# Scan stage of a state-space block: the multiply by B of one path in four by ScalarE and GpSimd, and the halves of delta*x spread in the other order

## The diff under test

Of the four paths of a group, path 3 is no longer multiplied by B on VectorE: ScalarE copies its delta*x from PSUM to the second half of a 512-column stretch of dxB in SBUF, and GpSimd multiplies it there by B. VectorE multiplies path 2 from PSUM into the first half of the stretch, and the second scan reads its 512 columns from there. TensorE spreads the second half of delta*x ahead of the first one, and waits for other events before it. GpSimd does the multiply of the next group ahead of the multiply by C of this one. After the last group GpSimd takes 512 columns of the multiply by C instead of 256, and VectorE 512 instead of 768.

```diff
--- before.py
+++ after.py
@@ -276,6 +276,8 @@
         parts_of_block = sem("delta_parts_ready")
         spread_x_done = sem("delta_x_spread")
         spread_done = sem("delta_spread")
+        x_copied = sem("last_path_delta_x_copied")
+        side_done = sem("last_path_delta_x_times_B")
         bmul_done = sem("delta_x_times_B")
         decay_done = sem("decays_ready")
         scan_done = sem("halves_scanned")
@@ -359,6 +361,12 @@
         def x_flat(g):
             return x_banks(g).rearrange("p b n -> p (b n)")
 
+        def second_half(g):
+
+            return dxB[g % 2][:, 0:2 * TOKENS]
+
+        LAST_PATH = slice(3 * TOKENS, 4 * TOKENS)
+
 
 
 
@@ -537,13 +545,15 @@
                 def spread_x(g):
 
                     pe.wait_ge(parts_of_block, 1 if g < GROUPS_OF_BLOCK else 2)
-                    for d in range(2):
-                        if g == 0:
+                    for d in (1, 0):
+                        if g == 0 and d == 0:
                             pe.wait_ge(rest_done, 1)
                         elif g == 1:
                             pe.wait_ge(bc_copied, 1)
-                        else:
-                            pe.wait_ge(scan_done, 2 * (g - 2) + d + 1)
+                        elif g >= 2 and d == 0:
+                            pe.wait_ge(scan_done, 2 * (g - 2) + 1)
+                        elif g >= 2:
+                            pe.wait_ge(bmul_done, 2 * (g - 2) + 2)
                         for s, k in enumerate(PATH_OF_SLOT):
                             if k // 2 == d:
                                 mm = spread_rows(x_banks(g), delta_x_parts, g, s, k)
@@ -1045,22 +1055,31 @@
 
                 dve.wait_ge(bc_copied, 1)
                 for g in range(GROUPS):
-                    now = x_flat(g)
-                    for d in range(2):
-                        dve.wait_ge(spread_x_done, 2 * g + d + 1)
-                        half_of = slice(2 * TOKENS * d, 2 * TOKENS * (d + 1))
-                        nc.vector.tensor_tensor(now[:, half_of], now[:, half_of], B_rows[:, half_of],
-                                                ALU.mult).then_inc(bmul_done, 1)
+                    now, second = x_flat(g), second_half(g)
+                    first = slice(0, 2 * TOKENS)
+                    dve.wait_ge(spread_x_done, 2 * g + 2)
+                    nc.vector.tensor_tensor(now[:, first], now[:, first], B_rows[:, first],
+                                            ALU.mult).then_inc(bmul_done, 1)
+                    dve.wait_ge(x_copied, g + 1)
+                    path = slice(2 * TOKENS, 3 * TOKENS)
+                    nc.vector.tensor_tensor(second[:, 0:TOKENS], now[:, path], B_rows[:, path],
+                                            ALU.mult).then_inc(bmul_done, 1)
                     if g >= HELD:
                         dve.wait_ge(y_part, g - HELD + 1)
-                    for d, order in enumerate((slice(0, 2 * TOKENS), slice(4 * TOKENS - 1, 2 * TOKENS - 1, -1))):
-                        dve.wait_ge(bmul_done, 2 * g + d + 1)
-                        dve.wait_ge(decay_done, 2 * g + d + 1)
-                        nc.vector.tensor_tensor_scan(state[g % HELD][:, order], decays[g % 2][:, order], now[:, order],
-                                                     0.0, ALU.mult, ALU.add).then_inc(scan_done, 1)
+                    dve.wait_ge(bmul_done, 2 * g + 1)
+                    dve.wait_ge(decay_done, 2 * g + 1)
+                    nc.vector.tensor_tensor_scan(state[g % HELD][:, first], decays[g % 2][:, first], now[:, first],
+                                                 0.0, ALU.mult, ALU.add).then_inc(scan_done, 1)
+                    dve.wait_ge(bmul_done, 2 * g + 2)
+                    dve.wait_ge(side_done, g + 1)
+                    dve.wait_ge(decay_done, 2 * g + 2)
+                    order = slice(4 * TOKENS - 1, 2 * TOKENS - 1, -1)
+                    nc.vector.tensor_tensor_scan(state[g % HELD][:, order], decays[g % 2][:, order],
+                                                 second[:, 2 * TOKENS - 1::-1], 0.0, ALU.mult,
+                                                 ALU.add).then_inc(scan_done, 1)
 
                 g = GROUPS - 1
-                part = slice(TOKENS, PATHS * TOKENS)
+                part = slice(2 * TOKENS, PATHS * TOKENS)
                 dve.wait_ge(scan_done, 2 * GROUPS)
                 nc.vector.tensor_tensor(state[g % HELD][:, part], state[g % HELD][:, part], C_rows[:, part],
                                         ALU.mult).then_inc(cmul_last, 1)
@@ -1305,6 +1324,16 @@
                 sc.wait_ge(bc_done, 1)
                 nc.scalar.activation(B_rows[:, :], dk_flat, ACT.Copy).then_inc(bc_copied, 1)
                 logarithm(1)
+
+                def copy_last_path(g):
+
+                    sc.wait_ge(spread_x_done, 2 * g + 1)
+                    if g >= 2:
+                        sc.wait_ge(scan_done, 2 * (g - 2) + 2)
+                    nc.scalar.activation(second_half(g)[:, TOKENS:], x_flat(g)[:, LAST_PATH],
+                                         ACT.Copy).then_inc(x_copied, 1)
+
+                copy_last_path(0)
                 high_parts(1)
 
                 def y_columns(first_block, last_block):
@@ -1320,6 +1349,8 @@
                 sc.wait_ge(a_done, 1)
                 sc.wait_ge(reset_done, 1)
                 for g in range(GROUPS):
+                    if g >= 2:
+                        copy_last_path(g)
                     sc.wait_ge(spread_done, g + 1)
                     for d in range(2):
                         if g >= 2:
@@ -1333,6 +1364,7 @@
                                 scale=a_neg[:, PATHS * g + k:PATHS * g + k + 1])
                         ins.then_inc(decay_done, 1)
                     if g == 0:
+                        copy_last_path(1)
                         sc.wait_ge(bc_done, 2)
                         nc.scalar.activation(C_rows[:, :], yb_flat, ACT.Copy).then_inc(bc_copied, 1)
 
@@ -1464,6 +1496,14 @@
                 nc.gpsimd.tensor_copy(ident_r[:, :], ident)
                 nc.gpsimd.tensor_copy(maskk[:, :], consts[:, CONSTS["maskk"]]).then_inc(masks_done, 1)
 
+                def last_path(g):
+
+                    pool.wait_ge(x_copied, g + 1)
+                    side = second_half(g)[:, TOKENS:]
+                    nc.gpsimd.tensor_tensor(side, side, B_rows[:, LAST_PATH], ALU.mult).then_inc(side_done, 1)
+
+                pool.wait_ge(bc_copied, 1)
+                last_path(0)
                 part = DELTA_BLOCKS[1]
                 for n, (whole, parts) in enumerate(((delta, delta_parts), (delta_x, delta_x_parts))):
                     pool.wait_ge(high_done, 3 + n)
@@ -1471,14 +1511,17 @@
                                                   ALU.subtract)
                 ins.then_inc(parts_of_block, 1)
 
+                last_path(1)
                 pool.wait_ge(bc_copied, 2)
                 for g in range(GROUPS):
                     now = state[g % HELD]
+                    if 2 <= g + 1 < GROUPS:
+                        last_path(g + 1)
                     if g < GROUPS - 1:
                         pool.wait_ge(scan_done, 2 * g + 2)
                         nc.gpsimd.tensor_tensor(now[:, :], now[:, :], C_rows[:, :], ALU.mult).then_inc(cmul_done, 1)
                     else:
-                        part = slice(0, TOKENS)
+                        part = slice(0, 2 * TOKENS)
                         pool.wait_ge(scan_done, 2 * g + 1)
                         nc.gpsimd.tensor_tensor(now[:, part], now[:, part], C_rows[:, part],
                                                 ALU.mult).then_inc(cmul_done, 1)
```

## The program it belongs to

```python
def step(h, inp):
    u_t, d_t, B_t, C_t = inp
    dA = jnp.exp(d_t[..., None] * As)
    h = h * dA + (d_t * u_t)[..., None] * B_t[:, :, None, :]
    y = jnp.einsum('bkcn,bkn->bkc', h, C_t)
    return (h, y)
h0 = jnp.zeros(u.shape[1:] + (As.shape[-1],), u.dtype)
_, ys = jax.lax.scan(step, h0, (u, d, Bt, Ct))
ys = jnp.moveaxis(ys, 0, -1)
return ys + Dsk[None, :, :, None] * xs
```

## The kernel as it stood

| what | value |
|---|---|
| time, median of 3 runs | 158.89 us (158.72 to 159.13) |
| time of the profiled execution | 158.98 us |
| its span, on the slowest core (core 2) | 157.2 us |
| spans of all cores | 155.9 to 157.2 us |
| granted TensorE clock, by core | 0.998 to 1.0 |
| busy of the whole span: TensorE, VectorE, ScalarE, GpSimd | 141.9, 92.4, 60.7, 51.7 us |
| busy from 50 to 60 us, in the scan stage: same order | 7.98, 10.00, 4.70, 6.90 us |

### One profiled run, no edit

One profiled execution on the slowest core, in us unless ns is written; L12 is line 12 of the kernel. 1 busy time (PEld: TensorE's weight loads), 2 busy tenths in 40 slices (PEclk: granted clock), 3 DMA queues, 4 the chain that ended last, 5 costly groups with the idle time before them and its releaser, 6 DMA issues.

```text
span 157.2 us, 3651 instructions; the slowest of 8 cores (155.9 to 157.2 us)
## 1 busy us (share of the span) xinstructions
PE 141.9 (90%) x1548; PEld 121.4 (77%) x1548; DVE 92.4 (59%) x202; ACT 60.7 (39%) x138; POOL 51.7 (33%) x55
## 2 busy tenths in 40 slices
PE   7899999798877887899999998899899898999993
PEld 7878689676655665788778877897777798999992
DVE  3548699999999999845245426871743505041111
ACT  3039667663355546001233343014247140362240
POOL 0340906677776677810600020059102103000000
PEclk9999999999999999999999999999999999999999
DMA  6899998999800000000000000000000000000000
GB/s 117 195 239 255 242 298 188 235 211 328 361 5 0 0 0 4 0 4 0 2 4 0 4 0 4 0 2 0 4 0 4 0 0 4 0 0 4 0 0 25
DMA packets 1986, 10.77 MB, mean 69 GB/s; under 512 B 353, under 2 KB 838, under 8 KB 1746
## 3 DMA queue, kind: packets, MB, share of 16 engines
q1 hardware_dynamic: 1970, 10.54, 26.1%
HBM read 10.45 MB, written 0.10 MB: 67 GB/s over the span
## 4 chain that ended last, share of the span: by engine, by line
PE 44%; DVE 7%; issue 5%; ACT 1%; POOL 1%; POOLq 0%; DVEq 0%
PE banks L454 15%; PE banks L686 7%; PE banks L449 6%; PE banks L873 5%; PE banks L724 2%; PE banks L629 2%; PE banks L716 2%; DVE states L1059 1%; PE banks L648 1%; DVE sp_three L1146 1%; PE banks L707 1%; DVE y_s L1143 1%; DVE y_s L1141 1%; PE banks L601 1%; PE banks L656 1%
## 5 line engine op out<-in xcount | busy, mean ns | idle before, releaser
L449 PE MATMUL banks<-warm 128*128 128x128 bf16 x438 | 31.3, 233 | 1.3 <-DVE warm L926 1.0
L449 PEld LDWEIGHTS banks<-warm 128*128 128x128 bf16 x438 | 28.8, 106 | 3.4 <-issue 1.0
L1479 POOL TENSOR_TENSOR states<-states,C_rows 128x1024 f32<-128x1024 f32 x11 | 26.2, 2383 | 11.7 <-DVE states L1059 10.2
L1059 DVE TENSOR_TENSOR_SCAN states<-sp_three,banks 128x512 f32<-128x512 f32 x24 | 27.9, 1203 | 0.3 <-ACT sp_three L1330 0.3
L532 PEld LDWEIGHTS banks<-parts,slot_store 128*128 128x128 f32 x192 | 23.8, 190 | 5.4 <-issue 5.3
L532 PE MATMUL banks<-parts,slot_store 128*128 128x256 f32 x192 | 26.4, 289 | 1.1 <-ACT sp_three L1330 0.8
L1330 ACT ACTIVATE sp_three<-banks,a_neg 128x255 f32<-128x255 f32 x48 | 18.8, 474 | 17.0 <-PE banks L532 17.0
L1124 DVE TENSOR_REDUCE slot_store<-banks 128x2 fp32r<-128x512 f32 (+1 forms) x18 | 9.7, 596 | 9.8 <-PE banks L686 9.8
L1052 DVE TENSOR_TENSOR banks<-banks,B_rows 128x512 f32<-128x512 f32 x24 | 15.3, 687 | 0.0
L454 PE MATMUL banks<-fT,w_up 96*128 96x128 f32 x120 | 14.5, 277 | 0.0
L454 PEld LDWEIGHTS banks<-fT,w_up 96*128 96x128 f32 x120 | 13.8, 192 | 0.3
(11 more groups left out here) (199 smaller groups left out, 195.3 us busy)
## 6 DMA issues: line engine op xcount, KB each, us to landing
w_up<-w_up_dram SPq DMA_DIRECT2D x1, 2880.0 KB, 29.8
w_dn<-w_dn_dram SPq DMA_DIRECT2D x1, 2880.0 KB, 35.8
w_qkv<-w_qkv_dram SPq DMA_DIRECT2D x2, 720.0 KB, 15.3
rows_of<-rows_of_dram SPq DMA_DIRECT2D x1, 770.0 KB, 11.3
w_o<-w_o_dram SPq DMA_DIRECT2D x2, 288.0 KB, 15.6
consts<-consts_dram SPq DMA_DIRECT2D x1, 474.0 KB, 7.3
second<-second_dram SPq DMA_DIRECT2D x1, 459.0 KB, 5.9
xT<-xT_dram SPq DMA_DIRECT2D x1, 192.0 KB, 2.9
```

The lines of the kernel that those rows point to most:

```text
L449: nc.tensor.matmul(where, warm[:, :], warm[:, :], start=True, stop=True, skip_group_check=True)
L1059: nc.vector.tensor_tensor_scan(state[g % HELD][:, order], decays[g % 2][:, order], now[:, order], 0.0, ALU.mult, ALU.add).then_inc(scan_do ...
L1479: nc.gpsimd.tensor_tensor(now[:, :], now[:, :], C_rows[:, :], ALU.mult).then_inc(cmul_done, 1)
```

## Measured

The edit cost 4.9% of the run time.

The kernel became slower: 166.54 us (166.33 to 167.72, 4 runs) against 158.84 us, a ratio of 1.049 (95% interval 1.046 to 1.053). A gain of 3.0 us was forecast; the loss is 7.7 us. The profiled execution took 167.72 us, and its spans by core were 161.8 to 165.7 us (median 162.6 us, before 156.2 us).

The account below looks back on a forecast made before the run. VectorE was taken to bound the scan stage at 3.41 us a group; 0.27 us less in 11 groups gave a 3.0 us gain, from 158.84 us to a forecast of 155.9 us, range 155.2 to 157.4 us.

Parts of the forecast that it names:

- VectorE sets the pace: Scan stage: VectorE, with no idle time named, takes 3.41 us a group, about 41 us over twelve groups.
- 256 columns less on VectorE: VectorE's multiply by B in each group: 0.27 us less, the small multiply about 0.41 us, the group 3.14 us.
- the second scan reads SBUF instead of PSUM: Second scan of each group: keeps its columns, and its new source in SBUF was counted as nothing.
- GpSimd's two multiplies: GpSimd in each group: 2383 ns by C and 738 ns for 256 columns, 3.12 us, nearly fill the period but fit.
- The rival on the slower side: GpSimd's two multiplies take 12% more, 3.50 us, and set the period; time about 159.9 us; slower had chance 0.06.
- Nothing is gained in the first group: First group: VectorE's scans waited 0.28 us for ScalarE's exponentials, so the shorter multiply gains only in 11 groups.
- The closing multiply counts as nothing: VectorE's multiply after the last scan: 256 columns fewer, but TensorE's last sum started well after it; nothing counted.

## Review

### Why the prediction was wrong

The main cause of the loss: the change gave the second scan two sources in SBUF, and such a VectorE instruction and a GpSimd multiply of SBUF tensors did not run at the same time in these traces: the one that came second waited for the whole of the other. The scan grew from 1.20 to 1.98 us, GpSimd's new multiply from 0.74 to 1.66 us, and a group of the scan stage from 3.41 to 3.94 us; the whole stage took 5.9 to 6.0 us longer. With the scan's operand and the small multiply's product put back into PSUM, and ScalarE's copy and both GpSimd multiplies still in place (though nothing reads their product for path 3), the scan took 1.19 us, GpSimd's multiply 0.73 us, a group 3.15 us and the kernel 157.38 us (ratio to before 0.987, 0.979 to 0.995). And where GpSimd ran nothing beside it, in the first group of a kernel without GpSimd's new multiply, the scan from two SBUF sources took 1.20 us: it is the meeting that costs, not the place of the operands.

Why the loop settles at 3.94 us: the scan shows itself started and waits until the multiply by C of the group before is over; GpSimd's next multiply waits until the scan is over; and only then comes the next multiply by C. What was to run side by side has become one chain: 2.33 us (from the start of the multiply by C to the start of GpSimd's new multiply) and 1.61 us (in which the rest of the scan, 1.08 us, and the rest of that multiply, 0.54 us, lie behind each other) make 3.94 us.

The Trainium skill states this on its page "SBUF — State Buffer", section "SBUF: two separate sides": VectorE, in an instruction with two SBUF inputs, and a GpSimd instruction that reads SBUF take a shared port pair as an exclusive lock and not by sharing its bandwidth; the one that starts first has it for its whole instruction, and the other "fully blocks". The trace agrees: the multiply by C kept its 2.37 us with the scan waiting beside it, and the scan ended 1.07 to 1.10 us behind that multiply's end, both with GpSimd's new multiply and without it.

Step by step:

- VectorE sets the pace, with 3.41 us a group: right for the kernel before.
- 256 columns less on VectorE are worth 0.27 us a group, and the small multiply takes 0.41 us: right. It took 406 ns, and with the scan's operand in PSUM a group was 3.15 us, 0.26 us under the old one. The stage then took 37.14 us instead of 39.91 us, 2.77 us less, where 3.0 us had been forecast.
- That the second scan reads SBUF instead of PSUM counts as nothing: this step failed; no reason was given for it. It cost 0.78 us of each scan, nearly three times what the shorter multiply saved, by way of the wait for GpSimd's multiply. The scans of the kernel before gave no warning, since all had one source in PSUM and took 1.20 us while GpSimd's multiply by C, 2.38 us, ran beside them.
- GpSimd's two multiplies are 3.12 us and fit: they fit when each runs at its own duration (a group of 3.15 us with the scan's operand in PSUM); in the changed kernel they filled 3.94 us.
- The rival on the slower side named GpSimd slowed by VectorE's extra SBUF reads, but priced it at 12% and 159.9 us, and slower had a chance of only 0.06. GpSimd's pair took 3.94 us instead of 3.12 us, 26% more, and VectorE was stretched as well.
- Nothing is gained in the first group: right; VectorE waited 0.56 us for ScalarE there, after 0.28 us before.
- The closing multiply counts as nothing: it cost a little. With both sources in SBUF it, too, waited for GpSimd's multiply, and took 1.58 us in place of 0.96 us. From the last scan's end to the norm's statistics that is 3.73 us instead of 3.56 us, on cores with an undisturbed clock.

The sum for such a core: on core 0 the stage, from the first scan's start to the last one's end, took 45.87 us instead of 39.91 us (+5.96 us), and its end 0.17 us more; from the norm's statistics on, it took 88.3 us as before. The median span rose by 6.4 us. The metric rose by 7.7 us because the slowest core counts, and in every run of the changed kernel the slowest core was one on which TensorE's clock had fallen (mean about 0.99 of the execution). In the profiled execution two cores had a mean clock of 0.57 for 4 us behind the stage and lost 1.3 and 1.5 us there against the others. The slower of the two had also begun its first scan late, at 26.41 us where the other cores did at 23.90 to 25.20 us (before, 24.16 to 25.42 us); why is not shown. Why the clock fell on these cores is not settled either. TensorE did wait more in the stage (from 50 to 60 us it was busy for 6.39 to 7.61 us by core, before 7.98 to 8.22 us), but of the two cores whose clock fell one has the lowest of these figures and the other the highest. And with matmuls added that fill most of the wait (busy 9.06 to 9.18 us) the clock still fell on one core of the profiled execution, and the time stayed at 166.67 us.

The order in which the halves are spread is innocent: with the new order alone the kernel took 158.90 us (ratio 0.999, 0.996 to 1.002). And GpSimd's load is not the cause: with its new multiply left out (path 3 then lacks its factor B) and the scan still from SBUF the kernel took 160.49 us, still slower than before (ratio 1.010, 1.007 to 1.012).

### What to carry to other kernels

Before an operand of a VectorE instruction moves from PSUM to SBUF, count its sources: with two in SBUF the instruction did not run beside GpSimd's multiplies here, and the price was the wait for such a whole multiply, which the trace shows as a longer duration (1.98 us for 1.20 us) and not as idle time. Where GpSimd is busy for most of a stage, keep one source of VectorE's long instructions in PSUM; here that turned a loss of 4.9% into a gain of about 1.3%. That kernel leaves GpSimd's product for path 3 unread, though, and one that brings it back to PSUM, at what cost, was not tried. When two engines' rows both grow, lay their timelines side by side: if one ends a fixed time behind the other's end, as this scan did by 1.07 to 1.10 us in each group, it waited.

### What the hardware showed that had not been expected

- The wait is for a whole instruction: a 1.2 us scan showed 1.98 us, and a 0.74 us multiply 1.66 us, while the instruction that had come first kept its 2.37 us.
- GpSimd's memsets did not take part. In the kernel before, VectorE's closing multiply of 768 columns, with both sources in SBUF, began at 65.37 us beside a memset that ran from 65.45 to 66.19 us, and took 0.96 us; an estimate from its smaller multiplies, 406 ns at 256 columns and 668 ns at 512, is 0.93 us.
- After a stage in which TensorE waited more, its clock fell to a mean of 0.57 of 2.4 GHz for 4 us on two of eight cores and not on the others; with the waits in the groups mostly filled it still fell on one core (0.73 for 4 us).
